# A four-layer graph network on 8 cores: one setup step split off, loads and queues reordered

### Which function is being tuned?

```python
# layer 0
norm = power(sum(adj, -1) + 1e-6, -0.5)
f_hom = (adj @ ((x @ theta) * norm)) * norm
gate = sigmoid(x @ W_t + b_t)
x = layernorm(x + elu(gate * f_hom + (1 - gate) * (x @ W_h)))
# layer 1
h = (1 + eps) * x + adj @ x
x = layernorm(x + relu(h @ W1 + b1) @ W2 + b2)
# layer 2: 1x1 conv, 17-tap conv, batch norms from constants; a nearness graph; a gated unit
x_conv = relu(bn2(conv17(relu(bn1(conv1(x))))) + x)
x_nmp = exp(-dist(s(x))) @ relu(x @ w_msg + b_msg)
x = layernorm(x + gru([x_conv, x_nmp], x))
# layer 3: 8 heads, masked by adj != 0, adj also as a bias
x = layernorm(x + attention(x, adj) @ W_o)
```

### What does the change do?

Four things: (a) `one_eps` is made by a step of its own, `shift_eps`, with a semaphore of its own, on which `scaled_ident` waits; the rest of `fold_norms` goes behind the second graph's `front_relu` on VectorE, and its GpSimd part, `batch_norm_roots`, behind `layer_norm(0, 0)`. (b) The loads come in a new order: xT 0 ahead of adjacency 0, transposed adjacency 0 ahead of the front constants, transposed adjacency 1 in eleventh place where it was fifteenth. (c) The idle-tile matmuls stand in other places, 27 as before. (d) The queues of all four compute engines have a new order, in the attention part mostly by a few places.

```diff
@@ -220,7 +220,7 @@
             return ready["weightT_act"], HEADS * a + h + 1 - by_dve
 
         products = """
-            w0_hom w0_het front_const layer_const conv2_loaded w_hi w_lo conv2_hi conv2_lo setup_dve setup_chain minus_half minus_we minus_ident bn_var bn_rstd stored
+            w0_hom w0_het front_const layer_const conv2_loaded w_hi w_lo conv2_hi conv2_lo setup_dve one_eps setup_chain minus_half minus_we minus_ident bn_var bn_rstd stored
             rows row_hi row_pair idle eps_ident adj_diag deg deg_eps norm hom_p het_p hom_in het gate_tanh agg0 hom_het gated mixed mixed_exp relu_part
             x1 agg1 hT hid_p hidT out1_p x1_b2
             x2 x2_pT x2T_hi x2T x2T_lo conv1_p c1_hi c1 c1_lo se_p factor_dve factor_act dist_round dist_split msg_p msg dist_p near nearT
@@ -275,31 +275,31 @@
             def load_conv2():
                 sp.dma_start(conv2_w, conv2).then_inc(ready["conv2_loaded"], 16)
 
-            load_adj(0)
             load_xT(0)
             load_rows()
+            load_adj(0)
             load_consts(0, D, "w0_hom")
             load_consts(D, START["ident"], "w0_het")
+            load_adjT(0)
             load_consts(START["ident"], LAYER_START, "front_const")
-            load_adjT(0)
+            load_adj(1)
             load_xT(1)
-            load_adj(1)
+            load_x(0)
+            load_adjT(1)
             load_xT(2)
-            load_xT(3)
-            load_x(0)
             load_adj(2)
-            load_x(1)
-            load_adjT(1)
             load_adj(3)
             load_consts(LAYER_START, SPLIT_START, "layer_const")
+            load_x(1)
+            load_split(0)
             load_adjT(2)
-            load_split(0)
+            load_adjT(3)
+            load_xT(3)
+            load_conv2()
+            load_x(2)
             load_split(1)
-            load_conv2()
             load_split(2)
-            load_x(2)
             load_x(3)
-            load_adjT(3)
             for g in range(LAST):
 
                 sp.wait_ge(ready["result"], T * (g + 1))
@@ -327,7 +327,7 @@
             def scaled_ident():
 
                 pool.wait_ge(ready["front_const"], 16)
-                pool.wait_ge(ready["setup_dve"], 1)
+                pool.wait_ge(ready["one_eps"], 1)
                 pool.tensor_scalar(eps_ident[:], const("ident"), one_eps[:], 1.0, ALU.mult, ALU.mult).then_inc(ready["eps_ident"], 1)
 
             def self_loops(g):
@@ -416,52 +416,52 @@
 
             setup()
             degree_norm(0)
+            scaled_ident()
+            self_loops(0)
+            degree_norm(1)
+            layer_norm(0, 0)
             batch_norm_roots()
-            scaled_ident()
-            degree_norm(1)
-            self_loops(0)
-            layer_norm(0, 0)
             degree_norm(2)
             self_loops(1)
+            residual_bias(0)
             self_loops(2)
-            residual_bias(0)
             layer_norm(0, 1)
-            degree_norm(3)
             layer_norm(1, 0)
             residual_bias(1)
             split_conv2(0)
             split_conv2(1)
             split_conv2(2)
+            residual_conv(0)
             split_conv2(3)
+            degree_norm(3)
             masks(0)
-            residual_conv(0)
+            near_edges(0)
             layer_norm(1, 1)
-            near_edges(0)
+            layer_norm(0, 2)
             layer_norm(2, 0)
+            residual_bias(2)
             residual_conv(1)
-            layer_norm(0, 2)
+            near_edges(1)
+            layer_norm(1, 2)
             masks(1)
-            near_edges(1)
-            residual_bias(2)
-            layer_norm(1, 2)
...
@@ -659,150 +659,150 @@
                 act.wait_ge(ready["o_pT"], e + 1)
                 act.activation(oT_all[:], att[:, 0:N], ACT.Copy).then_inc(ready["oT_all"], 1)
 
+            round_rows()
             degree(0)
-            round_rows()
             front_hom(0)
             front_het(0)
             front_gate(0)
             degree(1)
-            front_het(1)
             front_exp(0)
             front_hom(1)
+            front_het(1)
+            front_het(2)
+            front_gate(1)
             degree(2)
-            front_gate(1)
-            front_gate(2)
             keep_hT(0)
             front_exp(1)
             hidden(0)
             front_hom(2)
+            front_gate(2)
             degree(3)
             split_weights(0)
-            front_het(2)
-            split_weights(1)
-            front_het(3)
-            front_hom(3)
             keep_x2T(0)
             split_conv2(0)
             split_conv2(1)
-            messages(0)
-            split_conv2(2)
             keep_hT(1)
             conv1_out(0)
+            split_conv2(2)
             split_conv2(3)
-            hidden(1)
+            messages(0)
             squares(0)
             round_factors(0)
-            split_weights(2)
+            hidden(1)
...
@@ -863,9 +863,12 @@
                 free(dve.memset(factor_l[64:96], -0.5))
                 free(dve.memset(factor_r[96:128], -0.5))
 
+            def shift_eps():
+                dve.wait_ge(ready["front_const"], 16)
+                dve.tensor_scalar(one_eps[:], const("eps"), 1.0, None, ALU.add).then_inc(ready["one_eps"], 1)
+
             def fold_norms():
                 dve.wait_ge(ready["front_const"], 16)
-                free(dve.tensor_scalar(one_eps[:], const("eps"), 1.0, None, ALU.add))
                 dve.wait_ge(ready["bn_rstd"], 1)
                 for k, bn in enumerate(("bn1", "bn2")):
                     free(dve.tensor_tensor(bn_scale[:, k:k + 1], bn_rstd[:, k:k + 1], const(bn, 0, 1), ALU.mult))
@@ -1110,117 +1113,118 @@
 
             clear()
             split_rows()
-            fold_norms()
+            shift_eps()
             front_mix(0)
             front_relu(0)
             front_elu(0)
             front_norm(0)
             front_mix(1)
             front_relu(1)
+            fold_norms()
             front_elu(1)
             gin_out(0)
             split_weights(0)
             gin_norm(0)
             setup_edges()
             front_norm(1)
+            split_x2T(0)
+            split_c1(0)
+            embeddings(0)
+            split_factors(0)
+            front_mix(2)
+            front_relu(2)
+            gin_out(1)
             split_weights(1)
-            split_x2T(0)
-            embeddings(0)
-            split_c1(0)
-            split_factors(0)
-            gin_out(1)
-            front_mix(2)
             conv_residual(0)
             gin_norm(1)
             split_convT(0)
             split_nmpT(0)
+            front_elu(2)
             split_x2T(1)
             half_state(0)
             reset_state(0)
+            split_weights(2)
             gru_difference(0)
             gru_out(0)
-            split_weights(2)
             enter_moments(0)
...
@@ -1592,21 +1596,18 @@
                           ).then_inc(ready["wo_p"], 1)
 
             warm(13)
-            warm(1)
-            warm(1)
             project_hom(0)
-            warm(1)
-            warm(1)
             project_het(0)
             front_aggregate(0)
-            project_het(1)
-            project_hom(1)
             warm(1)
             warm(1)
             warm(1)
             warm(1)
+            warm(1)
+            warm(1)
+            project_hom(1)
+            project_het(1)
             project_het(2)
-            warm(1)
             front_aggregate(1)
             gin_aggregate(0)
             project_hom(2)
@@ -1614,29 +1615,31 @@
             warm(1)
             warm(1)
             gin_out(0)
-            project_hom(3)
             warm(1)
             warm(1)
+            warm(1)
+            project_hom(3)
             project_het(3)
+            warm(1)
+            warm(1)
+            warm(1)
+            turn_x2(0)
             front_aggregate(2)
-            turn_x2(0)
-            prime_score()
-            warm(1)
-            message(0)
             gin_aggregate(1)
             embed(0)
+            message(0)
             gin_hidden(1)
             conv2_hi_hi(0, 0)
             conv2_hi_hi(0, 1)
+            conv2_hi_lo(0, 0)
             gin_out(1)
-            conv2_hi_lo(0, 0)
+            distances(0)
             conv2_hi_lo(0, 1)
-            distances(0)
             conv2_lo_hi(0, 0)
             conv2_lo_hi(0, 1)
...
```

More of the change, by code:

```diff
@@ L709, in _ @@
             messages(1)
-            nearness(1)
             round_keys(0)
+            front_het(3)
             round_queries(0)
@@ L714, in _ @@
             seed(0, 1)
+            nearness(1)
             keep_values(0)
-            exponentials(0, 0)
+            conv_out(1)
             keep_hT(2)
@@ L719, in _ @@
             seed(0, 3)
+            round_nmpT(1)
             hidden(2)
-            round_nmpT(1)
+            exponentials(0, 0)
             exponentials(0, 1)
+            exponentials(0, 2)
+            keep_turned(0, 0)
             seed(0, 4)
             seed(0, 5)
```

(132 more changed lines are left out.)

93 lines of the change are left out of this document (43 added, 50 removed).

### Where does the old version spend its time?

How to read it: one execution, slowest core, us unless ns; L and a number is a source line. 1 busy time by engine, 2 the same in 40 slices (tenths; PEclk the granted TensorE clock), 3 DMA queues, 4 the chain that set the end, 5 groups by cost and what they waited for, 6 DMA issues and landing times.

```text
span 144.9 us, 3281 instructions; the slowest of 8 cores (143.9 to 144.9 us)
## 1 busy us (share of the span) xinstructions
PE 133.8 (92%) x1102; PEld 112.9 (78%) x1102; DVE 100.3 (69%) x365; ACT 98.2 (68%) x229; POOL 69.2 (48%) x100
## 2 busy tenths in 40 slices
PE   6999788999899999999999999999999999899960
PEld 2475666899899987998997789999959987689530
DVE  6147567429579878989869188797785886397462
ACT  3448286992456668999996999997938755636520
POOL 2346785999304092130385902015760039998213
PEclk9999999999999999999999999999999999999998
DMA  4889997000000000000000000000010000000111
GB/s 109 160 232 274 328 297 264 14 0 0 7 0 0 0 0 5 0 0 2 5 0 0 7 0 0 0 5 2 0 36 5 0 0 0 0 5 2 41 36 36
DMA packets 4196, 6.78 MB, mean 47 GB/s; under 512 B 466, under 2 KB 2516, under 8 KB 4052
## 3 DMA queue, kind: packets, MB, share of 16 engines
q1 hardware_dynamic: 4180, 6.57, 15.5%
HBM read 6.05 MB, written 0.52 MB: 45 GB/s over the span
## 4 chain that ended last, share of the span: by engine, by line
PE 60%; POOL 11%; ACT 6%; DVE 6%; DMA 6%; issue 5%; SPq 4%; POOLq 0%; DVEq 0%; ACTq 0%
PE layer_bank_b L1382 11%; PE turn_bank L1522 8%; DMA adjT_in<-in_adjT 6%; PE att_bank L1549 5%; PE score_bank L1498 5%; POOL conv_lo L354 3%; SPq L251 3%; PE layer_bank_a L1413 3%; POOL mask L374 3%; PE node_bank L1337 2%; PE turn_bank L1528 2%; POOL nearT L391 2%; PE node_bank L1270 2%; PE node_bank L1344 1%; PE turn_bank L1312 1%
## 5 line engine op out<-in xcount | busy, mean ns | idle before, releaser
L319 POOL TENSOR_SCALAR var_eps<-moments 128x2 f32<-128x2 f32 x15 | 4.0, 270 | 51.3 <-DVE moments L897 51.0
L1058 DVE CUSTOM_DVE_ANT_0 weights<-score_bank,mask 128x256 f32<-128x256 f32 x44 | 16.2, 420 | 5.8 <-issue 4.1
L622 ACT ACTIVATE score_bank<-adj_in,minus_we 128x512 f32<-128x512 f32 x22 | 14.9, 692 | 4.3 <-DVE lowest L1058 4.3
L1522 PE MATMUL turn_bank<-consts,weights 128*128 128x128 f32 x112 | 17.1, 275 | 0.6 <-DVE lowest L1058 0.4
L630 ACT ACTIVATE weights<-weights,lowest 128x256 f32<-128x256 f32 x32 | 14.0, 508 | 0.9 <-DVE lowest L1058 0.9
L1522 PEld LDWEIGHTS turn_bank<-consts,weights 128*128 128x128 f32 x112 | 12.5, 140 | 2.1 <-issue 1.5
L366 POOL TENSOR_TENSOR edge<-edge,mask 128x512 f32<-128x512 f32 x10 | 11.7, 1168 | 0.8
L321 POOL TENSOR_TENSOR rstd<-var_eps,minus_half 128x2 f32<-128x2 f32 x15 | 11.0, 736 | 1.3
L639 ACT ACTIVATE weightsT<-turn_bank 128x512 f32<-128x512 f32 x12 | 7.2, 598 | 6.4 <-PE turn_bank L1528 6.2
L1382 PE MATMUL layer_bank_b<-c_lo,conv_hi 128*128 128x256 f32 x68 | 9.6, 288 | 0.0
L1277 PE MATMUL layer_bank_c<-idle 128*128 128x512 bf16 x27 | 8.3, 438 | 1.3 <-POOL idle L324 1.3
(11 more groups left out here) (266 smaller groups left out, 411.2 us busy)
## 6 DMA issues: line engine op xcount, KB each, us to landing
weightsT<-in_conv SPq DMA_DIRECT2D x1, 1088.0 KB, 12.7
adj_in<-in_adj SPq DMA_DIRECT2D x4, 256.0 KB, 6.6
adjT_in<-in_adjT SPq DMA_DIRECT2D x4, 256.0 KB, 8.5
xT_in<-in_xT SPq DMA_DIRECT2D x4, 128.0 KB, 5.7
x_in<-in_x SPq DMA_DIRECT2D x4, 128.0 KB, 9.7
consts<-in_packed SPq DMA_DIRECT2D x1, 512.0 KB, 8.7
consts<-in_packed SPq DMA_DIRECT2D x1, 384.0 KB, 10.1
out<-result SPq DMA_DIRECT2D x3, 128.0 KB, 1.7
```

What stands on the lines that cost most here:

```text
L622: act.activation(score_bank(a, h)[:], adj_in[:, a].rearrange("p t m -> p (t m)"), ACT.Copy, scale=minus_we[:, h:h + 1]).then_inc(ready["se ...
L1058: dve.tensor_tensor_reduce(out=weights[:, h % GH, cols], in0=score_bank(a, h)[:, cols], in1=bias[:, cols], scale=1.0, scalar=HUGE, op0=ALU ...
L1522: last = pe.matmul(turn_bank(a, h)[:, k * N + t * P:k * N + (t + 1) * P], weights[:, h % GH, t * N + k * P:t * N + (k + 1) * P], const("id ...
```

### How long did it take before?

| what | value |
|---|---|
| device time, median of 3 runs | 146.78 us (146.77 to 147.49) |
| the profiled execution's own time | 146.82 us |
| its span, slowest core | 144.9 us (cores 143.9 to 144.9) |
| busy PE / DVE / ACT / POOL | 133.8 / 100.3 / 98.2 / 69.2 us |
| PE's idle-tile matmuls | 27, 8.3 us busy |
| chain that ended last | PE 60%, POOL 11%, ACT 6%, DVE 6%, DMA 6%, issue 5% |
| granted PE clock, by core | 0.988 to 0.999 |

### What was predicted before the run?

PE was taken as the limit, so only PE time freed in front counts: 0.9 us gained, 0.1 lost again in a front where PE is already 86% busy, 146.78 - 0.8 = 146.0 us, range 145.0 to 147.5.

### Did it help?

Slower: a run takes 0.56% more time than it did.

In one comparison on one chip the changed kernel took 147.84 us (median of 14 runs, 147.37 to 148.41) and the kernel before 147.03 (median of its 14). The ratio is 1.0056, with a 95% interval of 1.0041 to 1.0071. Ratios here leave out the rare slow executions, in which some cores had a lower granted clock (one of the kernel before's 14, at 161.11 us). In the two profiled executions the cores' spans were 144.7 to 145.8 us, against 143.9 to 144.9.

The account below looks back on a forecast made before the run.

Parts of the forecast that it names:

- Graph 1's transposed adjacency lands sooner, the second aggregation 0.3 us sooner: Front: 640 KB taken from ahead of this load, 2.2 us at 287 GB/s; PE's second aggregation only about 0.3 us sooner.
- six idle matmuls and graph 2's gate projection: PE between the first two aggregations: this work now stands there, so PE can't use all of the 2.2 us.
- The cost that it left small, the first adjacency behind xT: Front loads: first adjacency lands later, cost left small because its norm was ready before the projection that it scales.
- Graph 0's first normalised rows, and with them everything down to the first convolution, 0.6 to 1 us sooner: Front: x lands an estimated 0.9 us sooner and VectorE loses eight small steps, so all this comes 0.6 to 1 us sooner.
- The product of nearness and adjacency, which releases PE, follows: GpSimd's product, ending at 37.44 us and releasing PE, should come sooner by about as much as the first convolution.
- After that the same matrix work runs in nearly the same order: Behind the first 40 us: PE is the limit, so only PE time freed in front moves the end.
- the last 25 us hardly change: Kernel's end: holds the most PE idle time, 6.11 us, but its order was claimed to hardly change.
- The way to the other side: Later loads block an in-order queue for a microsecond, graph 1's stage slips: 147.8 us; slower by over 0.5% had 0.23.

### Why was the prediction wrong?

It forecast 146.0 us, a gain of 0.8; measured were 147.84 against 147.03, a loss of half a per cent, outside its range. Of the steps:

**"Graph 1's transposed adjacency lands sooner, the second aggregation 0.3 us sooner."** Right in kind, small in size. PE's 1.04 us wait for that transfer is gone, and the aggregation starts 0.13 us sooner (14.46 to 14.33, median of the cores). Another run with the old loads had 14.44, the runs with the new ones 13.90 to 14.33, so the gain is real and its size scatters. The step priced "six idle matmuls and graph 2's gate projection" between the two aggregations as new; in the kernel before there stood five and the same projection. The cost that it left small, the first adjacency behind xT, isn't settled: PE's first projection started at 6.67 us instead of 6.21, but at 6.79 in the run with the old loads.

**"Graph 0's first normalised rows, and with them everything down to the first convolution, 0.6 to 1 us sooner."** The rows themselves came 0.55 us sooner: the mechanism held. "With them everything" failed. VectorE's fold_norms now stands ahead of the end of graph 1's first layer, whose moments began 1.02 us later (18.75 to 19.77). Graph 0's second sum had to wait behind them: PE's products for it ended 0.55 us sooner, but VectorE began it 0.37 us behind their end instead of 0.04. The second rows' turn was 0.24 us sooner, the convolution's main part 0.42, and its last matmul 0.03 later. Its 1x1 part came 0.97 us sooner because graph 0's message products and a few small ones no longer stood ahead of it, though graph 2's aggregation, 0.9 us of PE, had moved in there; that is work displaced, not saved.

**"The product of nearness and adjacency, which releases PE, follows."** This is the step that sank the sum: the forecast took PE to be released by GpSimd's product at the gates of graph 0, as before, and so carried the front's gain to the end. The product did start 0.32 us sooner. But PE's release changed. In the kernel before, VectorE's sum that closes graph 0's convolution waited 0.57 us for PE. In the changed kernel a gapless VectorE queue stood ahead of it: graph 2's mix and relu, graph 1's moments, and the second split weights' 768-column subtraction, which took 1.61 us. The sum started 0.88 us later (36.37 to 37.25), and the gate products 0.74 (38.51 to 39.25).

**The main cause of the measured outcome is VectorE's new order behind the front.** It puts steps of graph 2 and the subtraction ahead of what PE waits for. Between the turn of graph 0's rows and its gate products the kernel takes 15.27 to 15.31 us on the eight cores, against 14.32 to 14.34: 0.95 us lost, more than the front gained. By PE's starts in the traces (medians, counted from the turn; they add up but for rounding) these are:

| piece on PE | us |
|---|---|
| sum with GpSimd's product starts sooner (12.90 to 12.70) | -0.20 |
| wait for VectorE's closing sum behind it | 0.37 |
| three products of graph 0's reset gate, moved behind that sum (0.36 also where nothing was waited for, with the split weights early) | 0.36 |
| wait for graph 1's rows, late on VectorE and, for that, on GpSimd | 0.24 |
| wait for VectorE's split of the closed convolution | 0.19 |

So 0.80 us are waits behind VectorE's queue, and 0.36 are PE's own order. What the runs add:

- With GpSimd's product made to start 1.13 us sooner behind the turn in the changed kernel, the closing sum came 0.33 us later and PE stood 0.79 us for it; the stretch grew to 15.62 us. So GpSimd's lateness with the product isn't the cause.
- With only the subtraction moved late in the kernel before, the stretch took 14.96 us, 0.63 more, all of it still there at PE's last matmul, and the kernel 147.61 us against 146.88, 1.0045 [1.0018, 1.0072]. There PE waited for the subtraction's own result, so this shows what one late VectorE step costs and that the cost is carried to the end, not the wait of the changed kernel.
- With the split weights alone put back early in the changed kernel, the closing sum came 0.59 us sooner, and PE no longer waited for it. But the stretch was only 0.18 us shorter, since the early subtraction made GpSimd's bias sum 1.62 us instead of 0.64, and the product 0.5 us later.
- With the whole stretch's order put back on all engines, split weights early, the stretch took 14.60 us and the gates started at 38.50 us; with the same order but the subtraction late, 14.91. Yet graph 1's convolution started 20.54 us behind the turn in both the first of these and the changed kernel (19.56 before): graph 2's relu, ELU and moments still stood ahead of its input in VectorE's queue. With these moved behind too, it started at 19.87.

**"After that the same matrix work runs in nearly the same order."** Not so in effect. Between the gates and the last part the kernel gives back part of its delay: 1.02 us at graph 0's scores, 0.47 at graph 2's weighted sums. The reordered last part takes 0.37 us more (15.14 to 15.51 us between the weighted sums of graphs 2 and 3), and with it put back 15.21. So "the last 25 us hardly change" was wrong by 0.3 us of its own; the whole kernel's interval is too wide to show that (147.82 us, 1.0064 [1.0028, 1.0099]).

**The way to the other side** named "the second split weights land late, a queue blocked, 147.8 us". The number is near to what happened, by another wait. No queue waited for the load: the subtraction had been put late in VectorE's own order, and took 1.61 us instead of 0.95.

**What stays open.** No run brought the whole time back. With the stretch's order put back the kernel was still 147.78 against 146.84 us; with graph 2's steps moved behind too, the scores came 1.65 us late, VectorE having stood 1.13 us for GpSimd's norm of graph 2, and the kernel took 148.21. The waits are read from the traces, and no run removed them one by one: 0.63 and 0.31 us are two answers for the subtraction, in two surroundings. Whether the new front would pay beside the old middle isn't settled either: two splices of it waited for a norm of GpSimd's, once with 1.6 us of PE and once with 3.48.

### What carries over to other kernels?

Where a transfer or a setup step is moved sooner, ask what stands in the queue of each in-order engine ahead of the next step that PE waits for; a wait removed early is worth little if a queue without gaps stands ahead of the later one. Note which engine released each wait on the chain, and how much slack the others had: here it was 0.57 us, and a subtraction of 1.61 us with another graph's steps ate it. Don't expect one move undone to give its cost back in a kernel whose engines are ordered against each other: here the wait moved on behind the gates. And compare stretches between two steps on all cores, which here spread by 0.04 us, while the whole time's interval was 0.15 to 0.35% wide on either side. Starts on the clock of two executions can mislead, as their fronts scatter by 0.3 us and more; count from a step that both share.

### What did the runs show of the hardware?

**VectorE and GpSimd lengthen each other.** The same subtraction of 768 columns took 0.95, 1.61 and 2.04 us, the longer two beside GpSimd's product of 1.28 to 1.44 us. The bias sum on GpSimd took 0.64 us, and 1.62 beside the 0.95 us subtraction; the relu on VectorE 0.42, and 1.40 beside GpSimd's product; GpSimd's 128x2 step on the moments 0.23, and 0.93 beside the subtraction. In the Trainium skill, "SBUF — State Buffer", section "Who interferes with whom", a VectorE instruction with two SBUF inputs is said to contend with a GpSimd instruction that reads SBUF. This case's traces agree: all these pairs have such operands, and the bias sum grew by 0.98 us, about the subtraction's 0.95. So moving a step can cost more than its own length, and moving it away can cost the other engine.

**The granted clock fell after one wait.** With the new front alone and GpSimd's norm late, PE stood for 3.48 us. Its granted clock was then 0.70 of full speed from 24 to 32 us and 0.88 from 32 to 40 (1.00 in both in the kernel before), that is, part of the time at the lower level, 1.2 instead of 2.4 GHz; the 128-column matmuls of graph 1's aggregation came 0.21 us apart instead of 0.11. That helps to make 3.48 us of waiting a loss of 5 us in the kernel (151.6 against 146.62). From 34.3 us on the convolution's matmuls came 0.12 us apart, as in the kernel before. By the Trainium skill, "TensorE: Matmul & The Clock Gate", section "Part 1: The HAM clock gate (the "warmup" mystery)", the default state is throttled and activity releases it. The trace agrees: the clock was low behind the wait, and the pace full again once PE had been busy.

**The start differs by core.** Of the 13 first idle-tile matmuls, 6 to 12 ran at the slow pace (0.43 instead of 0.22 us apart), depending on the core; the rows of the granted clock give 1.00 for the first 8 us all the same. But that count doesn't set a core's time: in the kernel before the slowest core had the fewest, 6. The turn of graph 0's rows spreads by 1.04 us over the eight cores in both kernels, and the stretch behind it by 0.04 at most; from the turn to the last result's end every core takes 118.3 to 118.4 us before and 119.3 to 119.5 after. The slowest core's time is thus mostly set by how its front went, and an effect of 0.3 us is better read from a stretch. What makes the fronts differ stays open.
